# A recommender kernel's rotated copies of x, loaded from a DRAM tensor that holds each feature row once

## Chip, core and metric

The kernel runs on one core of a Trainium2 chip. The metric is the device time of one execution in microseconds (us), as the median of several runs. 

## What is computed

For each of 2048 samples, 39 embedding rows of 32 floats are looked up, one in each of 39 tables. They make x, 39 features by 32 dimensions. A first layer multiplies every feature with every other one, dimension by dimension, and sums these products with weights W1 into 128 outputs; 64 of them are "hidden", 64 are final. A second layer does the same with x and the hidden 64 (weights W2, 128 outputs). The final outputs are summed over the 32 dimensions, joined with 16 dense inputs, and go through three small dense layers.

```python
e = jnp.stack([tbl_0[ids[:, 0]], ..., tbl_38[ids[:, 38]]], axis=1)     # 2048 x 39 x 32
...
conv1 = jnp.einsum('bid,bjd,ijk->bkd', x, x, W1.reshape(39, 39, 128))
hidden1, final1 = conv1[:, :64, :], conv1[:, 64:, :]
conv2 = jnp.einsum('bid,bjd,ijk->bkd', x, hidden1, W2.reshape(39, 64, 128))
z = jnp.sum(jnp.concatenate([final1, conv2], axis=1), axis=2)
h = jnp.concatenate([z, dense_ctx], axis=1)
h = jnp.maximum(h @ W_top1 + b_top1, 0.0)
h = jnp.maximum(h @ W_top2 + b_top2, 0.0)
return h @ W_top3
```

## The kernel before

The 2048 samples are cut into 16 tiles of 128, and each tile into two chunks of 64, so there are 32 chunks. Two tiles make a pair (`pair_body`); buffers that exist twice are chosen by the tile's number u in the pair, or by the chunk's number k in the tile.

**Look-up.** GpSimd (POOL) issues one indirect DMA for each feature and tile (`look_up`, line 285): 39 to a tile, 624 in all, each fetching 128 rows of 32 floats into a column range of `emb[u]`, samples on partitions. The features are in three parts (0 to 18, 19 to 31, 32 to 38) with a semaphore each (`gathered`). Before it fills `emb[u]` again, POOL waits for the ids of the new tile, for VectorE's transpose of the old one (`xt_ready`), and for its spill (`spilled`).

**Spill.** SyncE (SP) writes `emb[u]` to a DRAM tensor `xt[u]` in which the features are rows (`spill`, line 240). A row holds one feature: for each of the two chunks, 64 samples of 32 floats, 8192 bytes. There is one DMA for each part and chunk, 64 samples by 19, 13 or 7 features, in pieces of 32 floats (128 bytes). Rows 0 to 18 are written a second time, to rows 39 to 57 (`AGAIN` is 19, the largest rotation), so `xt[u]` has 58 rows. That makes 8 DMAs a tile, and `SPILLS` counts them.

**Rotated copies.** The products of all pairs of features are made from five buffers `x_copy[v]` with 117 partitions. Each interleaves three "thirds" (g = 0, 1, 2), each of which holds all 39 features rotated by a number r: partition 3i + g holds feature (i + r) mod 39. The table of the rotations is

```python
ROTATION = [(0, 0, 0), (1, 2, 5), (4, 10, 12), (15, 19, 18)]
...
ROTATION.append((0, LEFT))
```

and `LEFT` comes out as 16. SP loads a third with one DMA of 39 rows of 8192 bytes, from row r on, which row 39 and the ones behind it make possible (`load_copies`, line 256). There are 14 thirds, so 14 DMAs a chunk and 28 a tile. The order is `LOAD_ORDER`: v = 0, 4, 1, 2, 3. Copies 0 to 3 have two buffers, used in turn by chunks; copy 4 has one. Before it loads a buffer, SP waits until VectorE has multiplied what was in it (`multiplied`).

**Order on SP.** For each tile: the spill's DMAs, each part's behind a wait for its gathers; the ids of the tile after next; then, behind a wait for `spilled[u]`, the loads of chunk 0 and of chunk 1. All of this is one queue in program order.

**Compute.** For each chunk there are 7 steps (`PRODUCTS`), and a step multiplies two copies on VectorE (DVE, `multiply`, line 558, two instructions a step) into `blocks`, a ring of four slots. Before it uses a copy for the first time, it waits for `copied` of that copy, by the count that `loads_done` gives. TensorE (PE) multiplies the blocks with the weights into `hidden` (line 309). Copy 3, the last to be loaded, is used in steps 4, 5 and 6. Behind this come, for each chunk, sorting and transposing of the hidden rows, small matrix products of x and hidden (`gram_group`, line 325), their copy by ScalarE (line 470), and for each tile the final sums and the dense layers. DVE's transpose of `emb[u]` (line 541), which lets POOL go on, stands in step 3 of a tile's first chunk. The preparation at the start loads weights with DMAs of several shapes; one of them (line 195) loads the last 113 rows of W1's hidden columns, 256 bytes each.

Of the kernel before, what the change touches and what calls it, by code (L numbers as in the profile page):

```python
# [5 lines left out]
F32 = mybir.dt.float32  # L6
# [6 lines left out]
F = 39  # L13
D = 32
# [11 lines left out]
SAMPLES = HALF * Q  # L26
SLICE = HALF * D
COLS = Q * SLICE
THIRDS = 3
# [19 lines left out]
PARTS = [slice(0, 19), slice(19, 32), slice(32, F)]  # L49
# [4 lines left out]
ROTATION = [(0, 0, 0), (1, 2, 5), (4, 10, 12), (15, 19, 18)]  # L54
# [2 lines left out]
ROTATION.append((0, LEFT))  # L57
COPIES = len(ROTATION)

AGAIN = max(r for rs in ROTATION for r in rs)  # L60
XROWS = F + AGAIN


BANKS = 2
# [8 lines left out]
def since(count, first):  # L73
    return count >= first


def build(nc, dense, ids, tables, W_top1, b_top1, W_top2, b_top2, W_top3, W1, W2,
          fold_c, identf_c, xt, y_out):
    with ExitStack() as ctx:
        def sb(name, shape, dt):  # L80
            return ctx.enter_context(nc.sbuf_tensor(name, shape, dt))

        def sem(name):
            return ctx.enter_context(nc.semaphore(name))

        ids_tile = [sb(f"ids_tile{u}", [P, F], I32) for u in range(2)]
        emb = [sb(f"emb{u}", [P, F * D], F32) for u in range(NEMB)]
        gst = [sb(f"gst{u}", [P, PLACES, GS], F32) for u in range(2)]
        x_copy = [[sb(f"x_copy{u}_{s}", [ROWS, COLS], F32) for s in range(2 if u < 4 else 1)] for u in range(COPIES)]
# [61 lines left out]
        spilled = [sem(f"spilled{u}") for u in range(2)]  # L151
        copied = [[sem(f"copied{u}_{s}") for s in range(len(x_copy[u]))] for u in range(COPIES)]
# [20 lines left out]
        ids_t = ids.rearrange("(t p) f -> t p f", p=P)  # L173
        block = ctx.enter_context(nc.Block())

        SPILLS = 2 * (len(PARTS) + 1)
        N_GROUPS = len(GROUPS)
        PAIRS_A_CHUNK = STEPS * BANKS

        def pairs_done(chunk, t, bank):  # L180

            return PAIRS_A_CHUNK * chunk + BANKS * t + bank + 1

        def loads_done(u, tile, k):

            return 16 * len(ROTATION[u]) * (tile + 1 if len(x_copy[u]) == 2 else 2 * tile + k + 1)

        @block.sync
        def _(sp):
            sp.dma_start(ids_tile[0][:, :], ids_t[0]).then_inc(ids_loaded[0], 16)  # L190
            sp.dma_start(ids_tile[1][:, :], ids_t[1]).then_inc(ids_loaded[1], 16)
            sp.wait_ge(zeroed, 1)
            w1_hid = W1[0:(W1T - 1) * P, 0:HID].rearrange("(t p) k -> p t k", p=P)
            sp.dma_start(w1_in[:, 0:W1T - 1, :], w1_hid).then_inc(w1_loaded, 16)
            sp.dma_start(w1_in[0:W1LAST, W1T - 1, :], W1[(W1T - 1) * P:F * F, 0:HID]).then_inc(w1_loaded, 16)
            sp.dma_start(fold, fold_c).then_inc(fold_loaded, 16)
            sp.dma_start(identf[:, :], identf_c).then_inc(consts_loaded, 16)
            sp.dma_start(dense_in[:, :, :], dense.rearrange("(t p) c -> p t c", p=P)).then_inc(consts_loaded, 16)

            sp.wait_ge(zeroed, 4)  # L200
            sp.dma_start(w_fin2[:, 0:FH - 1, :],
                         W2[0:(FH - 1) * P, :].rearrange("(h p) n -> p h n", p=P)).then_inc(fin_loaded, 16)
            sp.dma_start(w_fin2[0:HID, FH - 1, :], W2[(FH - 1) * P:F * HID, :]).then_inc(fin_loaded, 16)
            w1_fin = W1[:, HID:HID + FIN1].rearrange("(i j) k -> j i k", j=F)
            for c in range(4):
                rows = slice(c * SLOT, (c + 1) * SLOT)
                top = slice(c * SLOT, c * SLOT + TOP)
                n = len(range(c, F, 4))
                n_top = len(range(c, TOP, 4))
                sp.dma_start(w_fin1[rows, 0:n, :], w1_fin[0:SLOT, c::4, :]).then_inc(fin_loaded, 16)  # L210
                sp.dma_start(w_fin1[top, F1A:F1A + n_top, :],
                             w1_fin[SLOT:F, SLOT + c::4, :]).then_inc(fin_loaded, 16)
                sp.dma_start(w_swapped[rows, 0:n_top, :],
                             w1_fin[SLOT + c::4, 0:SLOT, :].rearrange("i j k -> j i k")).then_inc(fin_loaded, 16)
            with nc.allow_non_contiguous_dma(reason="a few hundred words"):
                sp.dma_start(wt3[:, :], W_top3.rearrange("(m p) n -> p (m n)", p=P)).then_inc(mlp_loaded, 16)
                sp.dma_start(bias1[:, :], b_top1.rearrange("(m p) -> p m", p=P)).then_inc(mlp_loaded, 16)
                sp.dma_start(bias2[:, :], b_top2.rearrange("(m p) -> p m", p=P)).then_inc(mlp_loaded, 16)
            sp.dma_start(wt1a[:, :], W_top1[FIN1:FIN1 + CONV2, :]).then_inc(mlp_loaded, 16)
            sp.dma_start(wt1b[0:FIN1, :], W_top1[0:FIN1, :]).then_inc(mlp_loaded, 16)  # L220
            sp.dma_start(wt1b[FIN1:FIN1 + DENSE, :],
                         W_top1[FIN1 + CONV2:FIN1 + CONV2 + DENSE, :]).then_inc(mlp_loaded, 16)
            sp.dma_start(wt2[:, :, :], W_top2.rearrange("(m p) n -> p m n", p=P)).then_inc(mlp_loaded, 16)

            def spill(p, u):

                tile = 2 * p + u
                if since(tile, 2):
                    for v in range(COPIES):
                        for k in range(2):  # L230
                            if k or len(x_copy[v]) == 2:
                                sp.wait_ge(copied[v][k % len(x_copy[v])], loads_done(v, tile - 2, k))
                for s, part in enumerate(PARTS):
                    sp.wait_ge(gathered[u][s], 16 * (part.stop - part.start) * (p + 1))
                    runs = [(part.start, part.stop, part.start)]
                    if s == 0:
                        runs.append((0, AGAIN, F))
                    for first, end, row in runs:
                        for h in range(2):
                            sp.dma_start(  # L240
                                xt[u, row:row + end - first, h, :].rearrange("f (s d) -> s f d", d=D),
                                emb[u][h::2, first * D:end * D].rearrange("s (f d) -> s f d", d=D),
                            ).then_inc(spilled[u], 16)

            def load_copies(p, u, k):
                chunk = 4 * p + 2 * u + k
                if k == 0:
                    sp.wait_ge(spilled[u], 16 * SPILLS * (p + 1))
                for v in LOAD_ORDER:
                    ahead = len(x_copy[v])  # L250
                    if since(chunk, ahead):
                        sp.wait_ge(multiplied, pairs_done(chunk - ahead, COPY_USES[v][-1], BANKS - 1))
                    elif v == 4 and chunk == 0:
                        sp.wait_ge(cleared, 2)
                    for g, r in enumerate(ROTATION[v]):
                        sp.dma_start(x_copy[v][k % ahead][g::THIRDS, :],  # L256
                                     xt[u, r:r + F, k, :]).then_inc(copied[v][k % ahead], 16)

            def next_ids(p, u):
                sp.wait_ge(gathered[u][len(PARTS) - 1], 16 * (PARTS[-1].stop - PARTS[-1].start) * (p + 1))  # L260
                sp.dma_start(ids_tile[u][:, :], ids_t[bass.ds(2 * p + 2 + u, 1)].rearrange("o p f -> (o p) f")
                             ).then_inc(ids_loaded[u], 16)

            def pair_body(p, last_pair):
                for u in range(2):
                    spill(p, u)
                    if not last_pair:
                        next_ids(p, u)
                    for k in range(2):
                        load_copies(p, u, k)  # L270

            pair_body(0, False)
            for p in range(1, PAIRS - 1):
                pair_body(p, False)
            pair_body(PAIRS - 1, True)
            sp.wait_ge(y_ready, 1)
            sp.dma_start(y_out.rearrange("(t p) c -> t (p c)", p=P), y_row[:, :]).then_inc(stored, 16)
            sp.wait_ge(stored, 16)

        @block.gpsimd  # L280
        def _(pool):
            def look_up(u):
                for f in range(F):
                    s = [part.start <= f < part.stop for part in PARTS].index(True)
                    pool.indirect_dma_start(  # L285
                        out=emb[u][:, f * D:(f + 1) * D], out_offset=None, in_=tables[f],
                        in_offset=bass.IndirectOffsetOnAxis(ap=ids_tile[u][:, f:f + 1], axis=0),
                    ).then_inc(gathered[u][s], 16)
# [4 lines left out]
            for p in range(PAIRS - 1):  # L293
                for u in range(2):
                    pool.wait_ge(ids_loaded[u], 16 * (p + 2))
                    pool.wait_ge(xt_ready, 2 * p + u + 1)
                    pool.wait_ge(spilled[u], 16 * SPILLS * (p + 1))
                    look_up(u)
# [389 lines left out]
```

## Time and profile before

| | |
|---|---|
| median of 3 runs | 1051.84 us (1049.38 to 1052.94) |
| the profiled execution: its time | 1052.88 us |
| its span on the core | 1051.1 us |
| busy: PE, DVE, ACT, POOL | 802.5, 627.5, 565.9, 747.6 us |
| mean granted TensorE clock | 0.911 of full speed |
| DMA | 174624 packets, 175.76 MB, mean 167 GB/s |

The span runs from the first to the last instruction on the core; the time of the execution has 1.8 us more around it. Busy time of an engine is what its instructions took, without waits. The share of the DMA is the mean busy share of 16 DMA engines: one engine alone that is always busy shows as 0.0625, and short packets can overlap on an engine, so that the share can pass 1.

### The profile page before, as it was taken

How to read it: one execution, taken by the hardware profiler on the slowest of the kernel's cores; microseconds unless marked ns; L12 is line 12 of the kernel's file. 1: busy time of each engine (PE TensorE's matmuls, PEld its weight loads, DVE VectorE, ACT ScalarE, POOL GpSimd, SP SyncE). 2: the span in 40 equal slices, each digit the busy share in tenths (PEclk: the TensorE clock that was granted, in tenths of full speed). 3: DMA queues.
4: the chain of work that ended last, by engine and by line, in shares of the span. 5: the costliest groups of instructions: out<-in, count | busy, mean ns of one | idle time of the engine just before them, and what ended most of it. 6: DMA issues, size and time to landing. Idle time of an engine off the chain costs nothing.

```text
span 1051.1 us, 13261 instructions
## 1 busy us (share of the span) xinstructions
PE 802.5 (76%) x4685; PEld 455.1 (43%) x4685; DVE 627.5 (60%) x625; ACT 565.9 (54%) x1521; POOL 747.6 (71%) x628
## 2 busy tenths in 40 slices
PE   4026489696978779797988789697979989796986
PEld 3001235253544535353544536353544536353565
DVE  3329285674848376674838485674838584865720
ACT  0003636375766727575756737475755757474772
POOL 6778788877878788787878788887877787860000
PEclk9559798898999989998989989998988989898988
DMA  7468483848767385848667484848768584848200
GB/s 204 80 168 224 114 262 73 272 103 220 176 184 208 91 243 122 257 109 227 173 172 221 118 259 88 266 95 225 172 166 220 137 255 106 248 90 273 66 1 1
DMA packets 174624, 175.76 MB, mean 167 GB/s; under 512 B 145439, under 2 KB 156143, under 8 KB 156959
## 3 DMA queue, kind: packets, MB, share of 16 engines
q1 hardware_dynamic: 154591, 164.66, 56.0%
q0 software_dynamic: 19968, 10.26, 6.2%
q8 instruction: 37, 0.61, 0.2%
q14 instruction: 28, 0.23, 0.1%
HBM read 159.63 MB, written 15.21 MB: 166 GB/s over the span
## 4 chain that ended last, share of the span: by engine, by line
POOL 58%; issue 16%; DMA 8%; PE 6%; DVE 5%; SPq 4%; ACT 3%; POOLq 0%; ACTq 0%; DVEq 0%
POOL emb L285 58%; DMA x_copy<-xt 5%; SPq L256 4%; DVE blocks L558 3%; PE gram L325 2%; ACT arena L470 2%; PE hidden L309 2%; DMA emb<-in_tbl,ids_tile 1%; DMA xt<-emb 1%; PE fin L340 1%; DVE gst L541 1%; DVE gst L568 1%; ACT xdiag L456 0%; PE fin L364 0%; SPq L240 0%
## 5 line engine op out<-in xcount | busy, mean ns | idle before, releaser
L285 POOL DMA_INDIRECT emb<-in_tbl,ids_tile x624 | 747.4, 1198 | 192.0 <-issue 188.9
L558 DVE TENSOR_TENSOR blocks<-x_copy 117x1024 f32<-117x1024 f32 x416 | 483.9, 1218 | 357.1 <-DMA x_copy<-xt 251.2
L309 PE MATMUL hidden<-blocks,w_pairs 117*64 117x512 f32 x1792 | 463.8, 649 | 153.0 <-DVE blocks L558 151.1
L470 ACT ACTIVATE arena<-gram 32x240 f32<-32x240 f32 (+5 forms) x960 | 301.3, 314 | 367.4 <-PE gram L325 356.6
L309 PEld LDWEIGHTS hidden<-blocks,w_pairs 117*64 117x64 f32 x1792 | 134.9, 144 | 409.3 <-issue 243.3
L325 PE MATMUL gram<-xdiag,gst 128*103 128x156 f32 x1024 | 170.0, 317 | 65.3 <-DVE gst L568 58.8
L325 PEld LDWEIGHTS gram<-xdiag,gst 128*103 128x103 f32 x1024 | 143.8, 178 | 146.8 <-DVE gst L568 89.2
L456 ACT ACTIVATE xdiag<-gst 32x468 f32<-32x468 f32 (+1 forms) x256 | 119.3, 466 | 3.8
L340 PE MATMUL fin<-arena,w_fin 128*128 128x128 f32 x640 | 80.6, 284 | 2.6 <-ACT arena L470 2.6
L340 PEld LDWEIGHTS fin<-arena,w_fin 128*128 128x128 f32 x640 | 78.7, 201 | 2.7 <-ACT arena L470 2.7
L439 ACT ACTIVATE hid_high<-hidden 32x512 f32<-32x512 f32 x128 | 75.2, 587 | 1.9
L456 ACT ACT_TABLE_LOAD x1 | 1.3, 1283 | 92.2 <-DVE gst L541 92.2
L558 DVE TENSOR_TENSOR blocks<-x_copy,x_copy 117x1024 f32<-117x1024 f32 x32 | 38.0, 1227 | 3.8 <-PE hidden L309 3.8
L541 DVE STREAM_TRANSPOSE gst<-emb 128x1248 f32<-128x1248 f32 x16 | 39.5, 2469 | 0.0
L364 PE MATMUL fin<-act,wt 128*128 128x128 f32 x256 | 32.7, 281 | 8.8 <-ACT act L491 8.8
L445 ACT ACTIVATE hidden<-hidden 32x512 f32<-32x512 f32 x64 | 36.2, 566 | 1.4
L364 PEld LDWEIGHTS fin<-act,wt 128*128 128x128 f32 x256 | 29.8, 192 | 12.6 <-ACT act L491 12.6
L345 PE MATMUL fin<-arena,w_fin 128*64 128x128 f32 x384 | 30.9, 279 | 0.0
L568 DVE STREAM_TRANSPOSE gst<-hid_high 128x512 f32<-128x512 f32 x32 | 22.6, 707 | 8.0 <-ACT hid_high L439 8.0
L355 PE MATMUL misc<-z_conv,wt1a 128*128 128x128 f32 x128 | 25.5, 281 | 1.1 <-DVE z_rest L576 1.1
L345 PEld LDWEIGHTS fin<-arena,w_fin 128*64 128x64 f32 x384 | 23.4, 136 | 4.7 <-issue 2.8
L356 PE MATMUL misc<-z_rest,wt1b 80*128 80x128 f32 x128 | 25.2, 279 | 0.0
(40 smaller groups left out, 169.1 us busy)
## 6 DMA issues: line engine op xcount, KB each, us to landing
x_copy<-xt SPq DMA_DIRECT2D x448, 312.0 KB
emb<-in_tbl,ids_tile POOLq DMA_INDIRECT x624, 2.5
xt<-emb SPq DMA_DIRECT2D x64, 152.0 KB, 7.5
xt<-emb SPq DMA_DIRECT2D x32, 104.0 KB, 2.6
arena<-in_fold SPq DMA_DIRECT2D x1, 2688.0 KB, 11.1
xt<-emb SPq DMA_DIRECT2D x32, 56.0 KB, 2.1
wt<-in_W_top SPq DMA_DIRECT2D x1, 512.0 KB, 4.3
arena<-in_L_rec_W SPq DMA_DIRECT2D x1, 352.0 KB
```

What stands on the lines that cost most here:

```text
L256: sp.dma_start(x_copy[v][k % ahead][g::THIRDS, :], xt[u, r:r + F, k, :]).then_inc(copied[v][k % ahead], 16)
L285: pool.indirect_dma_start(out=emb[u][:, f * D:(f + 1) * D], out_offset=None, in_=tables[f], in_offset=bass.IndirectOffsetOnAxis(ap=ids_til ...
L309: mm = nc.tensor.matmul(hidden[64 * c:64 * c + 64, k % 2, bank, :], w_pairs[0:ROWS, t, bank * HALF_HID:bank * HALF_HID + HID], blocks[0:RO ...
L325: mm = nc.tensor.matmul(gram[0:GS, bank, r * GM:(r + 1) * GM], gst[k // 2][:, 2 * place + k % 2, 0:GS], xdiag[:, place, :], start=True, st ...
L340: mm = nc.tensor.matmul(fin_conv2, w_fin2[:, n, :], gram2[:, n, cols], start=(n == 0), stop=(n == FH - 1))
L345: mm = nc.tensor.matmul(fin_final1[64 * c:64 * c + 64, :], w_fin1[:, h, :], gram1[:, h, cols], start=(h < 2), stop=(h >= F1 - 2))
L364: mm = nc.tensor.matmul(outs2[:, m, :], wt2[:, c, m * P:(m + 1) * P], act1[:, c, :], start=(c == 0), stop=(c == T1 // P - 1))
L439: op = nc.scalar.activation(hid_high[32 * q:32 * q + 32, :], hidden[32 * other:32 * other + 32, k % 2, bank, :], ACT.Copy)
L456: op = nc.scalar.activation(xdiag[rows, places, q * F:(q + 1) * F], gst[k // 2][rows, 2 * places.start + k % 2:2 * places.stop:2, HID:GS], ...
L470: op = nc.scalar.activation(out[:, :, col:col + 2 * n].rearrange("p h (u b) -> p h u b", u=2), g[rows, i], ACT.Copy)
L541: nc.vector.transpose(gst[u][:, :, HID:GS].rearrange("p r f -> p f r"), emb[u][:, :].rearrange("p (f d) -> p f d", d=D)).then_inc(xt_ready, 1)
L558: nc.vector.tensor_tensor(blocks[0:ROWS, at:at + 2, :], two_slices(x_copy[u][k % len(x_copy[u])], bank), two_slices(x_copy[v][k % len(x_co ...
```

## The change

The DRAM tensor `xt[u]` gets 39 rows in place of 58, and rows 0 to 18 are spilled once: 6 spill DMAs a tile in place of 8. A third with rotation r over 0 is loaded by two DMAs: features r to 38 into its first 39 − r places, then features 0 to r − 1 into its last r places. Thirds without rotation (three of copy 0, one of copy 4) stay one DMA of 39 rows. `RUNS` lists the runs of each third, and `loads_done` counts them.

```diff
--- before.py
+++ after.py
@@ -57,8 +57,7 @@
 ROTATION.append((0, LEFT))
 COPIES = len(ROTATION)
 
-AGAIN = max(r for rs in ROTATION for r in rs)
-XROWS = F + AGAIN
+RUNS = [[[(0, F - r, r), (F - r, F, 0)] if r else [(0, F, 0)] for r in rs] for rs in ROTATION]
 
 
 BANKS = 2
@@ -173,7 +172,7 @@
         ids_t = ids.rearrange("(t p) f -> t p f", p=P)
         block = ctx.enter_context(nc.Block())
 
-        SPILLS = 2 * (len(PARTS) + 1)
+        SPILLS = 2 * len(PARTS)
         N_GROUPS = len(GROUPS)
         PAIRS_A_CHUNK = STEPS * BANKS
 
@@ -183,7 +182,7 @@
 
         def loads_done(u, tile, k):
 
-            return 16 * len(ROTATION[u]) * (tile + 1 if len(x_copy[u]) == 2 else 2 * tile + k + 1)
+            return 16 * sum(map(len, RUNS[u])) * (tile + 1 if len(x_copy[u]) == 2 else 2 * tile + k + 1)
 
         @block.sync
         def _(sp):
@@ -232,15 +231,11 @@
                                 sp.wait_ge(copied[v][k % len(x_copy[v])], loads_done(v, tile - 2, k))
                 for s, part in enumerate(PARTS):
                     sp.wait_ge(gathered[u][s], 16 * (part.stop - part.start) * (p + 1))
-                    runs = [(part.start, part.stop, part.start)]
-                    if s == 0:
-                        runs.append((0, AGAIN, F))
-                    for first, end, row in runs:
-                        for h in range(2):
-                            sp.dma_start(
-                                xt[u, row:row + end - first, h, :].rearrange("f (s d) -> s f d", d=D),
-                                emb[u][h::2, first * D:end * D].rearrange("s (f d) -> s f d", d=D),
-                            ).then_inc(spilled[u], 16)
+                    for h in range(2):
+                        sp.dma_start(
+                            xt[u, part, h, :].rearrange("f (s d) -> s f d", d=D),
+                            emb[u][h::2, part.start * D:part.stop * D].rearrange("s (f d) -> s f d", d=D),
+                        ).then_inc(spilled[u], 16)
 
             def load_copies(p, u, k):
                 chunk = 4 * p + 2 * u + k
@@ -252,9 +247,10 @@
                         sp.wait_ge(multiplied, pairs_done(chunk - ahead, COPY_USES[v][-1], BANKS - 1))
                     elif v == 4 and chunk == 0:
                         sp.wait_ge(cleared, 2)
-                    for g, r in enumerate(ROTATION[v]):
-                        sp.dma_start(x_copy[v][k % ahead][g::THIRDS, :],
-                                     xt[u, r:r + F, k, :]).then_inc(copied[v][k % ahead], 16)
+                    for g, runs in enumerate(RUNS[v]):
+                        for first, end, row in runs:
+                            sp.dma_start(x_copy[v][k % ahead][THIRDS * first + g:THIRDS * (end - 1) + g + 1:THIRDS, :],
+                                         xt[u, row:row + end - first, k, :]).then_inc(copied[v][k % ahead], 16)
 
             def next_ids(p, u):
                 sp.wait_ge(gathered[u][len(PARTS) - 1], 16 * (PARTS[-1].stop - PARTS[-1].start) * (p + 1))
@@ -679,7 +675,7 @@
     d = {n: nc.dram_tensor(n, a.shape, mybir.dt.from_np(a.dtype), kind="ExternalInput").ap()
          for n, a in arrays.items()}
     y = nc.dram_tensor("out_y", (B, 1), F32, kind="ExternalOutput").ap()
-    xt = nc.dram_tensor("xt", (2, XROWS, 2, SAMPLES * D), F32, kind="Internal").ap()
+    xt = nc.dram_tensor("xt", (2, F, 2, SAMPLES * D), F32, kind="Internal").ap()
     build(nc, d["in_dense_ctx"], d["in_ids"], [d[f"in_tbl_{f}"] for f in range(F)], d["in_W_top1"], d["in_b_top1"],
           d["in_W_top2"], d["in_b_top2"], d["in_W_top3"], d["in_L0_rec_W1"], d["in_L0_rec_W2"],
           d["in_fold"], d["in_identf"], xt, y)
```

SP's queue before, from the first tile's spill to the end of its loads (`xt<-emb` is the spill, `x_copy_0` and `x_copy_1` are the buffers of the two chunks, 39x2048 is rows by floats):

```order
L240 DMA xt<-emb 64x19x32 x4
L240 DMA xt<-emb 64x13x32 x2
L240 DMA xt<-emb 64x7x32 x2
L261 DMA ids_tile<-in_ids 128x39
L256 DMA x_copy_0<-xt 39x2048 x14
L256 DMA x_copy_1<-xt 39x2048 x3
L256 DMA x_copy_0<-xt 39x2048 x2
L256 DMA x_copy_1<-xt 39x2048 x9
```

The loads all have 39 rows.

SP's queue after the change, from the same place on:

```order
L235 DMA xt<-emb 64x19x32 x2
L235 DMA xt<-emb 64x13x32 x2
L235 DMA xt<-emb 64x7x32 x2
L257 DMA ids_tile<-in_ids 128x39
L252 DMA x_copy_0<-xt 39x2048 x4
L252 DMA x_copy_0<-xt 23x2048
L252 DMA x_copy_0<-xt 16x2048
L252 DMA x_copy_0<-xt 38x2048
L252 DMA x_copy_0<-xt 1x2048
L252 DMA x_copy_0<-xt 37x2048
L252 DMA x_copy_0<-xt 2x2048
L252 DMA x_copy_0<-xt 34x2048
```

The spill has two DMAs fewer, and behind the four thirds without rotation the loads come in pairs of runs with 39 rows together.

The same queue, the next rows:

```order
L252 DMA x_copy_0<-xt 5x2048
L252 DMA x_copy_0<-xt 35x2048
L252 DMA x_copy_0<-xt 4x2048
L252 DMA x_copy_0<-xt 29x2048
L252 DMA x_copy_0<-xt 10x2048
L252 DMA x_copy_0<-xt 27x2048
L252 DMA x_copy_0<-xt 12x2048
L252 DMA x_copy_0<-xt 24x2048
L252 DMA x_copy_0<-xt 15x2048
L252 DMA x_copy_0<-xt 20x2048
L252 DMA x_copy_0<-xt 19x2048
L252 DMA x_copy_0<-xt 21x2048
```

Here the other runs of copies 1, 2 and 3 follow; a run of 18 rows closes the chunk, which has 24 loads, and the second chunk's loads have the same shapes.

## Rows read from the trace of the kernel before

**Rows 1.** The page, span and busy time of each engine

```profile
span 1051.1 us, 13261 instructions
...
PE 802.5 (76%) x4685; PEld 455.1 (43%) x4685; DVE 627.5 (60%) x625; ACT 565.9 (54%) x1521; POOL 747.6 (71%) x628
```

**Rows 2.** The page, DMA queues (packets, MB, share of 16 engines) and issues

```profile
q1 hardware_dynamic: 154591, 164.66, 56.0%
q0 software_dynamic: 19968, 10.26, 6.2%
...
x_copy<-xt SPq DMA_DIRECT2D x448, 312.0 KB
...
xt<-emb SPq DMA_DIRECT2D x64, 152.0 KB, 7.5
```

**Rows 3.** Groups by line, costliest (busy us, mean ns | idle before, releasers)

```profile
L285 POOL DMA_INDIRECT emb<-in_tbl,ids_tile x624 | 747.4, 1198 | 192.0 <-issue 188.9 <-DMA ids_tile<-in_ids 2.2 <-DVE gst L541 0.9
```

**Rows 4.** The chain that ended last, by engine, share of the span

```profile
POOL 58%; issue 16%; DMA 8%; PE 6%; DVE 5%; SPq 4%; ACT 3%; POOLq 0%; ACTq 0%; DVEq 0%
```

**Rows 5.** Pieces of that chain near 114 us (start us, us, what)

```profile
114.17 2.28 DMA emb<-in_tbl,ids_tile
...
151.70 2.40 DVE gst L541
154.18 1.78 POOL emb L285
```

**Rows 6.** DMA queues, 951 to 972 us (packets, MB, share of 16 engines)

```profile
q1 hardware_dynamic: 923, 5.68, 82.5%
```

**Rows 7.** DMA queues, 3.5 to 4.2 us

```profile
q1 hardware_dynamic: 790, 0.20, 126.9%
```

**Rows 8.** DMA queues, 5.70 to 6.05 us

```profile
q1 hardware_dynamic: 25, 0.01, 8.0%
```

**Rows 9.** SP, in order of time (start us, us, engine, line, out<-in, count)

```profile
2.15 0.59 SPq L195 DMA_DIRECT2D arena<-in_L_rec_W  x1
...
59.63 21.80 SPq L256 DMA_DIRECT2D x_copy<-xt  x28
...
116.47 1.25 SPq L240 DMA_DIRECT2D xt<-emb  x2
...
119.58 22.21 SPq L256 DMA_DIRECT2D x_copy<-xt  x28
```

**Rows 10.** DMA queues, 979.5 to 980.2 us

```profile
q1 hardware_dynamic: 5, 0.02, 5.8%
```

**Rows 11.** Windows (busy us and instructions of each engine, clock, DMA share, GB/s)

```profile
7.00:10.00 3.00, 0.00 (x0) 0.00 (x0) 2.90 (x4) 0.00 (x0) 2.39 (x3) 1.00 0.92 393
...
119.00:121.00 2.00, 0.00 (x0) 0.00 (x0) 0.00 (x0) 1.96 (x4) 1.52 (x2) 1.00 0.16 31
...
126.00:131.00 5.00, 0.00 (x0) 0.00 (x0) 0.78 (x1) 0.75 (x3) 3.78 (x5) 0.50 0.91 248
```

**Rows 12.** DMA queues, 100 to 113 us

```profile
q1 hardware_dynamic: 6169, 0.87, 41.8%
q0 software_dynamic: 334, 0.17, 7.3%
```

**Rows 13.** Line 256, duration of an issue in ns, min/median/max

```profile
L256 SPq DMA_DIRECT2D x_copy<-xt x448: 720/729/1258, 59.6 to 964.9; - x150
```

**Rows 14.** DVE, last chunk, in order of time

```profile
992.66 2.32 DVE L558 TENSOR_TENSOR blocks<-x_copy 117x1024 f32<-117x1024 f32 x2
998.25 4.63 DVE L558 TENSOR_TENSOR blocks<-x_copy 117x1024 f32<-117x1024 f32 x4 [3.28 <-PE hidden L309]
```

## The prediction

> **What bounds the kernel now.** I read the page first. POOL has 747.6 us of busy time in a span of 1051.1 [rows 1], less than PE's 802.5, but the share of an engine does not say who sets the pace. DMA comes next: the loads are 448 transfers of 312 KB, the hardware queue they run on is busy for 56.0% of 16 engines' span and the gathers' queue for 6.2% [rows 2]; no limit, as an average. The groups by line tell more: POOL's 624 look-ups take 747.4 us, and of its idle time 188.9 us is its own issue and 0.9 us a wait for DVE [rows 3]. So POOL goes from one look-up to the next all the way: (747.4 + 188.9) / 624 = 1.50 us each, 39 of them 58.5 us a tile, 16 tiles 936 us, and some 110 us of the last tile's work behind them. The chain that ended last agrees, with 58% POOL and 16% issue [rows 4]. The way from a tile's last gather (114.17 us) over spill, loads and first products to the transpose that lets POOL refill the buffer, and POOL's next look-up at 154.18, takes 40.0 us [rows 5]. POOL works on the other tile's 58.5 us meanwhile, so in the steady state this way has 18.5 us to spare.
>
> **On how many DMA engines a transfer runs.** This decides the case, and an average hides it. From 951 to 972 us POOL is idle and SP has loads of 39 rows queued up, yet the queue is busy for 82.5% of 16 engines, that is 13.2 [rows 6]. 39 = 3 × 13. Two transfers of W1 with the same packets of 256 bytes show the rest. While the one with 128 partitions runs, 790 packets pass in 0.70 us, at 126.9% (packets overlap on an engine) [rows 7]. Of the other, with 113 rows, 25 packets in 0.35 us, at 8.0%, are all that runs from 5.70 to 6.05 us [rows 8]; SP gave it out at 2.15 [rows 9], behind the first. 1129 packets a us against 71, and 126.9 against 8.0: a ratio of 16 to 1. So 128 rows ran on 16 engines, 39 on 13, and 113, a prime, on one. Rounding up (3 rows an engine) would explain 39 but give 113 rows 15 engines. I take the largest number up to 16 that divides the rows. And since several loads of 39 rows are queued at 951 to 972 and the share still stays at 13, each used the same 13; I conclude that all sets begin at the same engine, and call it the first.
>
> The Trainium skill, page "DMA: Bandwidth & Descriptors", section "Why a DMA increments its semaphore by 16 and not by 1", states this as a rule: the largest count up to 16 that divides the slowest dimension of both sides, on the lowest-numbered engines for DMAs from SP. The trace agrees at 16, 13 and 1; that a set of one is the first of the thirteen no row shows. With the rule's second half the sum is the one below, without it rival B.
>
> **The change, part by part.**
>
> *Rows on the first engine.* Before, a chunk gives it 14 × 3 = 42 rows of 8192 bytes. After, by dividing: 39 rows on 13 engines, four times, 12 rows. The long runs: 38 rows on 2 engines 19, 37 on one 37, 34 on 2 17, 35 on 7 5, 29 on one 29, 27 on 9 3, 24 on 12 2, 20 on 10 2, 21 on 7 3, 23 on one 23: 140. The short runs: 1, 2, 5, 4, 10, 12, 15 and 16 rows give one row each, 18 rows on 9 give 2, and 19, a prime, 19: 29. Together 181, against 71 or so on the second engine and 30 to 40 on the others.
>
> *A row's time.* With 13 engines at work: 82.5% × 16 × 21 us / 693 rows (5.68 MB) = 0.40 us [rows 6]. Alone: the last two rows of the last tile's loads and three tiny packets take 5.8% × 16 × 0.70 = 0.65 us [rows 10], so up to 0.32 a row. Large packets at the start move 393 GB/s over 0.92 × 16 engines [rows 11], 26.7 GB/s an engine or 0.307 us a row. I take 0.31 for a row alone. About 42 rows meet the other engines' work as before (0.40), the other 139 run almost alone: 42 × 0.40 + 139 × 0.31 = 59.9 us a chunk, **119.8 us a tile**. The ends are 111.1 (0.307 throughout) and 144.8 (0.40 throughout).
>
> *Why the first engine's queue sets the pace.* Loads wait for products of two chunks before, done long ago, so SP always has the next one to give, and no chunk is complete without the first engine. Only at a tile's start does it run dry: the spill's packets stand behind the old loads, and the new loads wait for `spilled`.
>
> *The spill.* It falls from 464 to 312 packets of 128 bytes an engine and tile. One takes 41.8% × 16 × 13 us / 6169 = 14.1 ns [rows 12], so 4.4 us stay, 2.1 us go. From the last spill's issue at 116.47 to the first load's at 119.58 are 3.1 us [rows 9], and to the load's data about 1.5 more (the DMA share of 119 to 121 us is still 0.16 [rows 11]): 4.6 us. A tile's start costs 9.0 us, 15 times 135 us.
>
> *The gathers* share the engine: 78 packets a tile of 6.2% × 16 × 1051.1 / 19968 = 52 ns [rows 2] are 4.1 us, for 14 tiles 57 us. At the low end nothing, if they slip between loads.
>
> *SP's issues.* 48 loads, 6 spills and the ids make 55 a tile in place of 37, at 0.73 us [rows 13] 40 us of the new 133. Hidden; nothing else waits on SP. If SP blocks because the first engine's ring is full, that engine has work, so it costs nothing either.
>
> *What is covered.* POOL's 58.5 us a tile, DVE's 39 and PE's 50 (busy times / 16 [rows 1]) fit into 133. While PE waits its clock falls: it stands at 0.50, the 1.2 GHz level, after PE had nothing to do [rows 11]. Even twice its 50 us would fit.
>
> *Start and end.* The first load's data come at 59.63 + 1.5 = 61 us [rows 9]. After the last row lands, steps 4 to 6 of chunk 31 remain, six multiplies of 1.2 us, and from their end at 1002.88 [rows 14] to 1051.1 are 48.2: 55 us, and 5 for a lower clock.
>
> **Sum.** 61 + 16 × 119.8 (1917) + 135 + 57 + 60 = 2230 us of span, 2232 with the 1.8 us around it. The profiled execution (1052.9) is 0.1% over the median, so I say **2230**. Ends: 61 + 1778 + 66 (tile starts at the spill's 4.4) + 55 = 1960, and 61 + 2317 + 135 + 57 + 60 = 2630.
>
> **Rivals.**
>
> **A. Runs are spread evenly, whatever their length, and it is not slower.** If each engine gets 546 / 16 = 34 rows a chunk, a tile's loads take 27 us where they took 34, and POOL's 58.5 us stay the bound. It decides at 58.5 − 9.0 − 4.1 = 45 us of rows a tile, 57 rows a chunk on the fullest engine. The removed copies stand in the first part's spill, ahead of the last part, off the way; only the last tile's first five loads (copies 0 and 4, 1.2 us each on 13 engines) gain, a fifth of 6 us. 1050 to 1053 us. For it speaks only that the 113 rows were one transfer of small packets; against it the 82.5%. 6%, of it 2 faster, 3 the same, 1 slower.
>
> **B. One engine a run, but not always the same one.** Then a 37-row run takes 37 × 0.31 = 11.5 us on its engine, where a load took 3 rows, 1.2 us. A tile's first chunk comes up to 20 us later, POOL's slack of 18.5 is about used up, and the last tile adds 15 to 30: 1065 to 1120 us. Against it: the 13 engines did not move on from load to load. 5%.
>
> **C. The row stays at 0.40 us** even when the engine is alone, if rows are slow for a reason of their own. The upper end, 2630 us. Against it rows 10 and 11. 5%.
>
> **Numbers.** 84% for the forecast, 5 for C, 5 for B, 6 for A. What a measurement can tell from no change is about 0.3%, 3 us. Faster 2%, same 3%, slower 95%. The range, 1960 to 2630, takes the forecast's bounds and C, 89% together, and leaves out A and B.
>
> **What would show it.** Right: a page whose DMA row stands at 1 to 4 tenths over the span in place of 8; long stretches in which the queue's share is 6 to 9% with 8 KB packets, about 26 GB/s; DVE's wait for `x_copy` at well over 1000 us; POOL idle for more than half a tile; a tile each 130 us or so; PE's clock near 0.5 for long stretches. Wrong: shares of 80% and more in the load stretches (A), several engines busy with a span near 1100 (B), or a period set by SP's issues.

## The result and the profile after

The changed kernel takes 2.03 times as long: 2134.25 us (2130.15 to 2138.29, 10 runs) against 1051.91 for the kernel before, measured beside it; ratio 2.0317 with a 95% interval of 2.0268 to 2.0366. The forecast was 2230, range 1960 to 2630.

The page of the changed kernel, lines that answer to [rows 1 to 4]:

```profile
span 2134.4 us, 13549 instructions
...
PE 931.7 (44%) x4685; PEld 494.5 (23%) x4685; DVE 632.1 (30%) x625; ACT 565.8 (27%) x1521; POOL 643.2 (30%) x628
...
PEclk7566666667666676766676666676676667677669
DMA  5313232232323323232232223223232332212210
...
q1 hardware_dynamic: 115071, 159.67, 24.2%
q0 software_dynamic: 19968, 10.26, 3.2%
...
SPq 48%; DMA 37%; DVE 5%; PE 4%; issue 2%; POOL 2%; ACT 1%; DVEq 0%; ACTq 0%
SPq L252 40%; DMA x_copy<-xt 36%; SPq L235 8%; DVE blocks L554 4%; POOL emb L281 2%; PE gram L321 2%; PE fin L336 1%; DMA xt<-emb 1%; PE hidden L305 1%; ACT arena L466 1%; DVE gst L564 0%; PE misc L367 0%; DMA emb<-in_tbl,ids_tile 0%; ACT hid_high L435 0%; ACT xdiag L452 0%
...
L281 POOL DMA_INDIRECT emb<-in_tbl,ids_tile x624 | 643.0, 1030 | 1189.2 <-DVE gst L537 971.4
```

Bytes and packets fell (154591 to 115071 on the loads' and spills' queue), and that queue's share went from 56.0% to 24.2% while the time doubled. So the DMA engines together have far more room than before, yet the chain that ended last is loads (`x_copy<-xt` 36%) and SP's issues of them (line 252, 40%); POOL went from 58% to 2%.

Who waited for whom:

```profile
DVE blocks L554 <- DMA x_copy<-xt: 1410.2, 125, 35.9
...
POOL emb L281 <- DVE gst L537: 971.4, 13, 76.2
POOL emb L281 <- issue: 215.6, 610, 30.0
```

DVE stands idle for the copies for two thirds of the span. POOL, which before had waited 0.9 us for DVE, now waits 971.4: it is no longer the pace.

SP in order of time (start, us, engine, line, out<-in, count):

```profile
59.31 101.40 SPq L252 DMA_DIRECT2D x_copy<-xt  x48
160.76 24.79 SPq L235 DMA_DIRECT2D xt<-emb  x6
185.59 0.62 SPq L257 DMA_DIRECT2D ids_tile<-in_ids  x1
187.36 100.50 SPq L252 DMA_DIRECT2D x_copy<-xt  x48
...
1932.12 23.96 SPq L235 DMA_DIRECT2D xt<-emb  x6
1957.65 97.95 SPq L252 DMA_DIRECT2D x_copy<-xt  x48
```

From the first tile's first load to the last tile's are 1957.65 − 59.31 = 1898.3 us, **126.6 us a tile** where it was 58.5. The 48 loads of a tile take SP 98 to 101 us, 2.0 to 2.1 us each on average. Before, an issue took 0.73 us in the median and 1.26 at most [rows 13]. Now the median is 0.80 (duration of an issue in ns, min/median/max):

```profile
L252 SPq DMA_DIRECT2D x_copy<-xt x768: 432/802/10166, 59.3 to 2053.8; - x192
```

So most issues take about as long as before, and some more than ten times as long; what stretches them is looked into below.

One engine at work, seen in the DMA queues from 120 to 130 us (line of shares in tenths, packets, queue):

```profile
DMA  1001011100000000000000000000000000000000
...
DMA packets 45, 0.30 MB, mean 30 GB/s; under 512 B 8, under 2 KB 8, under 8 KB 8
...
q1 hardware_dynamic: 45, 0.30, 7.6%
```

37 packets of 8 KB (45 less the 8 short ones) pass in 10 us at 7.6% of 16 engines, 1.2 engines, 30 GB/s. The digits 1 (10% and more, over 1.6 engines) stand at the start of the stretch, where a second engine has rows too. From 125 to 130 us it is one engine:

```profile
DMA packets 20, 0.13 MB, mean 26 GB/s; under 512 B 4, under 2 KB 4, under 8 KB 4
...
q1 hardware_dynamic: 20, 0.13, 6.3%
```

16 packets of 8 KB in 5 us, 0.31 us each, at 6.3% of 16 engines, 1.0 engine. All this time SP is in one issue: that of a load of two rows, begun at 121.42 us, takes it 10.08 us.

A tile's start, DMA queues from 183 to 189 us:

```profile
DMA  2100000399999999999920989541200000000009
...
DMA packets 3004, 0.47 MB, mean 79 GB/s; under 512 B 2957, under 2 KB 2996, under 8 KB 2996
...
q1 hardware_dynamic: 2921, 0.43, 46.0%
```

Read the shares from left to right, 0.15 us a digit: the old loads have ended, the spill's 128-byte packets fill all engines for some 3 us, and after 1.5 us of nothing the first packets of 8 KB come in the last digit. Of the 3004 packets of these 6 us only 8 have 8 KB or more.

The last steps on DVE:

```profile
2077.86 2.36 DVE L554 TENSOR_TENSOR blocks<-x_copy 117x1024 f32<-117x1024 f32 x2 [3.15 <-DMA x_copy<-xt]
2082.54 4.63 DVE L554 TENSOR_TENSOR blocks<-x_copy 117x1024 f32<-117x1024 f32 x4 [2.32 <-PE hidden L305]
```

DVE has the last copy at 2077.86, so it is taken to land at 2077.8; 56.6 us remain to the end of the span.

### The profile page after: what moved, and what is told of

Same layout as the page of the kernel before. It is cut to its first block, busy times and chain, and to the rows that moved or that the text cites. A ratio compares the mean times of both kernels' runs of the same rounds, so it can differ in the third digit from the quotient of the medians.

```text
span 2134.4 us, 13549 instructions
## 1 busy us (share of the span) xinstructions
PE 931.7 (44%) x4685; PEld 494.5 (23%) x4685; DVE 632.1 (30%) x625; ACT 565.8 (27%) x1521; POOL 643.2 (30%) x628
## 3 DMA queue, kind: packets, MB, share of 16 engines
q1 hardware_dynamic: 115071, 159.67, 24.2%
## 4 chain that ended last, share of the span: by engine, by line
SPq 48%; DMA 37%; DVE 5%; PE 4%; issue 2%; POOL 2%; ACT 1%; DVEq 0%; ACTq 0%
SPq L252 40%; DMA x_copy<-xt 36%; SPq L235 8%; DVE blocks L554 4%; POOL emb L281 2%; PE gram L321 2%; PE fin L336 1%; DMA xt<-emb 1%; PE hidden L305 1%; ACT arena L466 1%; DVE gst L564 0%; PE misc L367 0%; DMA emb<-in_tbl,ids_tile 0%; ACT hid_high L435 0%; ACT xdiag L452 0%
## 5 line engine op out<-in xcount | busy, mean ns | idle before, releaser
L305 PE MATMUL hidden<-blocks,w_pairs 117*64 117x512 f32 x1792 | 565.5, 767 | 1122.6 <-DVE blocks L554 1122.0
L281 POOL DMA_INDIRECT emb<-in_tbl,ids_tile x624 | 643.0, 1030 | 1189.2 <-DVE gst L537 971.4
L305 PEld LDWEIGHTS hidden<-blocks,w_pairs 117*64 117x64 f32 x1792 | 146.7, 161 | 1447.6 <-DVE blocks L554 1194.8
L321 PE MATMUL gram<-xdiag,gst 128*103 128x156 f32 x1024 | 192.5, 346 | 36.5 <-DVE gst L564 29.8
L321 PEld LDWEIGHTS gram<-xdiag,gst 128*103 128x103 f32 x1024 | 164.4, 199 | 139.1 <-DVE gst L564 81.4
L336 PE MATMUL fin<-arena,w_fin 128*128 128x128 f32 x640 | 86.0, 296 | 2.6 <-ACT arena L466 2.6
L336 PEld LDWEIGHTS fin<-arena,w_fin 128*128 128x128 f32 x640 | 85.6, 215 | 2.7 <-ACT arena L466 2.7
L360 PE MATMUL fin<-act,wt 128*128 128x128 f32 x256 | 32.7, 281 | 21.8 <-ACT act L487 21.8
```

What stands on the lines that cost most here:

```text
L281: pool.indirect_dma_start(out=emb[u][:, f * D:(f + 1) * D], out_offset=None, in_=tables[f], in_offset=bass.IndirectOffsetOnAxis(ap=ids_til ...
L305: mm = nc.tensor.matmul(hidden[64 * c:64 * c + 64, k % 2, bank, :], w_pairs[0:ROWS, t, bank * HALF_HID:bank * HALF_HID + HID], blocks[0:RO ...
L321: mm = nc.tensor.matmul(gram[0:GS, bank, r * GM:(r + 1) * GM], gst[k // 2][:, 2 * place + k % 2, 0:GS], xdiag[:, place, :], start=True, st ...
L336: mm = nc.tensor.matmul(fin_conv2, w_fin2[:, n, :], gram2[:, n, cols], start=(n == 0), stop=(n == FH - 1))
L360: mm = nc.tensor.matmul(outs2[:, m, :], wt2[:, c, m * P:(m + 1) * P], act1[:, c, :], start=(c == 0), stop=(c == T1 // P - 1))
```

## The experiments

The names below are those of the runs. First come four kernels to tell the total of rows on the first engine from the number of loads.

**cut_all.** Six lengths of run are cut once more:

```diff
+CUT = {38: 32, 37: 32, 34: 32, 29: 28, 23: 16, 19: 16}
+RUNS = [[[(s, s + n, row + s - first) for first, end, row in third
+          for s, n in ([(first, CUT[end - first]), (first + CUT[end - first], end - first - CUT[end - first])]
+                       if end - first in CUT else [(first, end - first)])] for third in copy] for copy in RUNS]
```

> The changed kernel with six lengths of run cut once more (38 into 32 + 6, 37 into 32 + 5, 34 into 32 + 2, 29 into 28 + 1, 23 into 16 + 7, 19 into 16 + 3): 30 loads a chunk in place of 24, the same bytes, the DRAM tensor still with 39 rows. My theory (rows on the first engine decide): 53 rows a chunk in place of 181, some 50 us a tile with its start, below POOL's 58.5, so 1040 to 1060 us. Rival 1 (the number of loads, or SP's time to issue them, decides): 60 loads a tile in place of 48, so slower than the change, 2134 x 60 / 48 = 2670 us. Rival 2 (writing a third in pieces or the smaller tensor costs by itself): it stays near 2130 us.

Measured: 1053.22 us, 1.002 times the kernel before (0.9995 to 1.0045). With a quarter more loads than the change, and the same bytes, all of the loss is gone. Its SP shows 60 loads in 42 us, 0.70 each, and the look-ups are without waits again:

```profile
59.01 42.03 SPq L256 DMA_DIRECT2D x_copy<-xt  x60
101.09 14.64 SPq L239 DMA_DIRECT2D xt<-emb  x6
117.61 41.81 SPq L256 DMA_DIRECT2D x_copy<-xt  x60
```

```profile
POOL emb L285 <- issue: 189.0, 620, 0.3
...
POOL emb L285 <- DVE gst L541: 0.9, 3, 0.3
```

So the changed kernel's 2.1 us an issue is no price of issuing: SP was held up. The 10.08 us of one issue, during which one engine worked, point to that engine's backlog; no view shows the queue itself. Both rivals fall.

**cut_single** and **cut_two** use the same lines with fewer lengths in the table:

```diff
-CUT = {38: 32, 37: 32, 34: 32, 29: 28, 23: 16, 19: 16}
+CUT = {37: 32, 29: 28, 23: 16, 19: 16}
...
+CUT = {37: 32, 19: 16}
```

> Only the four lengths that go to one engine (37, 29, 23, 19) are cut; 38 and 34 rows stay whole, on two engines. My theory: 12 + 71 = 83 rows a chunk on the first engine, of them 42 at 0.40 us and 41 at 0.305 (what the changed kernel's last tile shows: 118.2 us for 362 rows): 58.6 us a tile and 8 us for its start and gathers, over POOL's 58.5. 61 + 16 x 58.6 + 15 x 6 + 14 x 2 + 57 = 1174 us, 1120 to 1230. If the sets of one engine began elsewhere than the sets of two, the 38 and 34 rows would not have been on the queue that sets the pace, and cutting all of the single ones would leave 12 + 51 + 20 = 83 or fewer too, but the change itself would then have had at most 116 rows and 1500 us.

> Only 37 and 19 are cut. My theory: 130 rows a chunk on the first engine: 2 x (42 x 0.40 + 88 x 0.305) = 87.3 us a tile; 61 + 16 x 87.3 + 90 + 28 + 57 = 1633 us, 1560 to 1700, so the time falls on a line with the rows between cut_single and the change. A rival in which the number of loads counts (26 a chunk here, 28 and 30 in the other two) has no reason for such steps.

Measured: 1230.2 us (ratio 1.1695, 1.1655 to 1.1735) and 1646.58 us (1.5678, 1.5613 to 1.5744). cut_two is in its range; cut_single is 0.2 us over the upper end of its own and 56 us over its sum. A tile takes 69.5 us there by SP's loads instead of the 66.6 of the sum (58.6 and 8):

```profile
130.25 45.96 SPq L256 DMA_DIRECT2D x_copy<-xt  x56
...
199.79 46.02 SPq L256 DMA_DIRECT2D x_copy<-xt  x56
...
269.28 46.93 SPq L256 DMA_DIRECT2D x_copy<-xt  x56
```

With 83 rows on the first engine, dividing gives 81 to the second, so the extra rows are not alone at work, and 0.305 us for them was too little. With 130 against 77 it fits (1633 against 1646.58). The packet records point the same way: over all engines a packet of 8 KB took 0.408 us in the median before, 0.371 in cut_single, 0.320 in cut_two and 0.312 in the change.

**one_split** goes back to the kernel before and splits one third of the 14 (`load_copies` goes through `RUNS` as in the change), where the theory expected to see nothing:

```diff
+SPLIT = (19,)
+RUNS = [[[(0, F - r, r), (F - r, F, F)] if r in SPLIT else [(0, F, r)] for r in rs] for rs in ROTATION]
...
-return 16 * len(ROTATION[u]) * (
+return 16 * sum(map(len, RUNS[u])) * (
```

> The kernel before, with 58 rows and 8 spills, but the third with rotation 19 is loaded as 20 + 19 rows: 15 loads a chunk, 60 rows on the first engine, 19 of them from one transfer. My theory: 2 x (42 x 0.40 + 18 x 0.305) + 8 = 53 us a tile, still under POOL's 58.5, so no change: 1040 to 1060 us. Rival (a transfer on a single engine delays each tile, whatever the total): some 6 us more a tile at the start of its products, 1060 to 1150 us.

Measured: 1065.21 us, ratio 1.0143 (1.0111 to 1.0175). The expectation missed, and the rival's range holds it. SP's waits in the kernel before, in cut_all and in one_split, a fence each (line, waited for: us in total, times, longest):

```profile
SPq L240 <- DMA emb<-in_tbl,ids_tile: 226.9, 34, 14.1
```

```profile
SPq L239 <- DMA emb<-in_tbl,ids_tile: 104.2, 25, 16.6
```

```profile
SPq L242 <- DMA emb<-in_tbl,ids_tile: 38.0, 12, 14.4
```

Where SP waits for the gathers ahead of a spill, the loads are in time for POOL. This reserve was 226.9 us over the span, is 104.2 with 53 rows, and 38.0 with 60: the loads' queue has all but caught up with POOL.

POOL itself, though, does not yet wait for it in one_split (busy us, mean ns | idle before, releasers):

```profile
L288 POOL DMA_INDIRECT emb<-in_tbl,ids_tile x624 | 755.8, 1211 | 192.3 <-issue 189.9 <-DMA ids_tile<-in_ids 2.4
```

Its idle time is that of the kernel before (192.0 [rows 3]). Its look-ups are longer, 1211 ns against 1198, which makes 8.4 of the 14.1 us between the two profiled spans (1065.2 and 1051.1); the rest comes mostly behind the last look-up. Why the look-ups are longer is not shown; in the other kernels here at POOL's pace their mean lies between 1190 and 1204. So waits of POOL do not explain the 1.4%.

Whether the loss comes by the queue's rows, or because 19 rows on one engine are late, one_split can't say; two more runs were made for that.

**split_5** and **split_10** change only the table: `SPLIT = (5,)` and `SPLIT = (10,)`.

> After the miss of one_split (1.4% slower where no change was expected): the kernel before with the third of rotation 5 loaded as 34 + 5 rows, 17 rows each on two engines and one row each on five: 57 rows a chunk on the first engine, 15 loads a chunk. Theory 1 (the total on the first engine counts, and 57 to 60 rows is where it reaches POOL's pace): about as one_split or a little less, 1052 to 1065 us. Theory 2 (in one_split the 19-row transfer on one engine, the last to land of a chunk, did it): 17 rows on two engines in the middle of the chunk delay nothing, so within 3 us of the kernel before.

> The same with the third of rotation 10, as 29 + 10 rows: 69 rows a chunk on the first engine. Theory 1: 138 rows a tile by the slope between one_split (120 rows, loads of 50.5 us a tile) and cut_single (166 rows, some 64 us) are 56 us, with the tile's start of 8 us 64 against POOL's 58.5, so 15 x 5.5 = 83 us over the kernel before: 1110 to 1150 us. Theory 2: 29 rows on one engine delay by some 4 us more than 19 did, once a tile at most: 1070 to 1100 us.

Measured: 1055.14 us (1.0048, 1.002 to 1.0075) and 1144.29 us (1.0875, 1.0833 to 1.0917). split_10 is within the first theory's range and 44 us over the second's. split_5 alone would not have decided: its 4.7 us lie in the first theory's range and not far over the 3 of the second. In split_10 POOL does wait, though the profile names nothing for it: its idle time under "issue" is 273.2 us, single ones up to 10.0, where one_split has 189.9 and 0.3 at most.

```profile
POOL emb L288 <- issue: 273.2, 623, 10.0
```

The rows count; that a late single transfer adds a little of its own in one_split is not excluded.

The next runs take the change apart.

**after_again** is the change itself, as a yardstick, and **split_58** the kernel before with every third split:

> The change as it is, as the yardstick for the two runs beside it: 2134 us, 2.03 times the kernel before.

```diff
-SPLIT = (19,)
+SPLIT = range(1, F)
```

> The kernel before, with 58 rows in the DRAM tensor and 8 spills a tile, but every third with a rotation loaded in the same two runs of rows as in the change. My theory: the runs are the whole cost, and the two spills that the change saves are worth 152 packets of 14.1 ns on each DMA engine, 2.1 us a tile at the tile's start, 15 x 2.1 = 32 us: 2134 + 32 = 2166 us, 2150 to 2185. Rival: the spills lie beside the loads' tail on the other engines, so 2134 us. If the smaller tensor were to blame, this kernel would be back at 1050.

Measured: 2133.22 and 2165.87 us (ratios 2.0253, 2.0144 to 2.0362, and 2.0564, 2.0453 to 2.0674). The difference of 32.7 us is the price of the two removed spills, 2.2 us for each of 15 tile starts, where the sum had 2.1. The smaller tensor is not to blame.

**no_gathers** leaves out the look-ups behind the first two tiles, and lowers the three waits for gathers to the first pair's count:

```diff
-            for p in range(PAIRS - 1):
-                for u in range(2):
-                    pool.wait_ge(ids_loaded[u], 16 * (p + 2))
-                    pool.wait_ge(xt_ready, 2 * p + u + 1)
-                    pool.wait_ge(spilled[u], 16 * SPILLS * (p + 1))
-                    look_up(u)
...
-sp.wait_ge(gathered[u][s], 16 * (part.stop - part.start) * (p + 1))
+sp.wait_ge(gathered[u][s], 16 * (part.stop - part.start))
```

> The changed kernel without the gathers behind the first two tiles (the later tiles compute on the first two tiles' rows). What the prediction's sum had: the gathers' packets cost the first engine 4.1 us a tile, 57 us in all, so 2134 - 57 = 2077. What the trace of the change lets me think now: 120.4 us from one tile start to the next with gathers, 118.2 in the last tile without, so 14 x 2.2 = 31 us: 2103, 2090 to 2115. Rival: they slip in between for nothing, 2134.

Measured: 2104.57 us, 28.6 less than after_again, 2.0 us for each of 14 tiles. The gathers do cost something, half of what the sum had.

**other_rotations** keeps every line of the change and takes other numbers:

```diff
-ROTATION = [(0, 0, 0), (1, 2, 5), (4, 10, 12), (15, 19, 18)]
+ROTATION = [(11, 11, 27), (12, 13, 32), (15, 21, 0), (26, 30, 6)]
-ROTATION.append((0, LEFT))
+ROTATION.append((11, 11 + LEFT))
```

A third's numbers may all be moved by the same amount, since only their differences decide which features meet; so they were moved to where both runs divide well.

> The changed kernel with another table of rotations that gives the same products: (11, 11, 27), (12, 13, 32), (15, 21, 0), (26, 30, 6) and (11, 27). Runs now have 11 and 28, 12 and 27, 13 and 26, 32 and 7, 15 and 24, 18 and 21, 30 and 9, 33 and 6 rows: 27 loads a chunk, 48 rows on the first engine in place of 181. My theory: POOL's pace again, 1040 to 1055 us, with no line of the program changed but the two with the numbers. Rival (two runs to a third cost by themselves): with more loads than the change (27 against 24) over 2130 us.

Measured: 1050.88 us, ratio 1.001 (0.9985 to 1.0035). A DRAM tensor without repeated rows and thirds in two runs cost nothing that can be measured here, with no long run on one or two engines.

**spill_only** loads every third from row 0, and so leaves the runs out:

```diff
-RUNS = [[[(0, F - r, r), (F - r, F, 0)] if r else [(0, F, 0)] for r in rs] for rs in ROTATION]
+RUNS = [[[(0, F, 0)] for r in rs] for rs in ROTATION]
```

> The changed kernel with all rotations left out (every third is loaded from row 0, so the products of different features are not formed): 39 rows in the DRAM tensor, 6 spills a tile, 14 loads of 39 rows a chunk as in the kernel before. It shows what the removed spills are worth by themselves. My theory: they stand in the first part, ahead of the last part's gathers, off POOL's pace: 1045 to 1055 us, no difference from the kernel before. Rival: 2.1 us a tile come back, 1051 - 34 = 1017 us.

Measured: 1048.55 us, ratio 0.9985 (0.9967 to 1.0004). The 2.2 us a tile that the saved spills are worth on a full queue are worth nothing that can be measured where POOL sets the pace.

All of them by the rows a chunk gives to the first engine, counted by dividing:

| rows | kernel | us | ratio to before |
|---|---|---|---|
| 42 | spill_only | 1048.55 | 0.9985 |
| 48 | other_rotations | 1050.88 | 1.001 |
| 53 | cut_all | 1053.22 | 1.002 |
| 57 | split_5 | 1055.14 | 1.0048 |
| 60 | one_split | 1065.21 | 1.0143 |
| 69 | split_10 | 1144.29 | 1.0875 |
| 83 | cut_single | 1230.2 | 1.1695 |
| 130 | cut_two | 1646.58 | 1.5678 |
| 181 | the change (after_again) | 2133.22 | 2.0253 |
| 181 | split_58, 8 spills | 2165.87 | 2.0564 |

Flat to 53 rows, half a per cent at 57, then a slope. From 60 to 69 rows it is 79.1 us for 9 × 32 = 288 rows, 0.275 us each; from 83 to 130 416.4 / 1504 = 0.277; from 130 to 181 486.6 / 1632 = 0.298. (split_5, one_split and split_10 have 8 spills; from 69 to 83 the 33 us of that have to be taken off first: 118.6 / 448 = 0.265.) The number of loads, 14 to 30 a chunk, shows no part in it: the kernels with 27 and 30 are among the fastest.

## Why the prediction came out as it did

**The step that decided held.** 13 engines for 39 rows, one for a prime, and sets that share their first engine: 181 rows a chunk. Were the single runs on an engine that the sets of two do not use, the fullest would have had their 109 rows and at most its 35 of the longer sets, 144 rows; at 0.33 us a row (59.3 us for 181) that is 2 × 144 × 0.33 + 8 = 103 us a tile and not 126.6 (the expectation of cut_single puts this bound at 116 rows, too low: it left out most of the longer sets). On the second engine of the sets of two they would have met as many rows as on the first, so the times do not tell these two apart. The Trainium skill's rule ("DMA: Bandwidth & Descriptors", section "Why a DMA increments its semaphore by 16 and not by 1": the lowest-numbered engines) agrees with these times, also for sets of one, which no row had shown ahead of them; which number the shared engine has they do not show. Of the other engines the prediction said 30 to 40 rows; by dividing it is 72 on the second and 35 down to 1 on the rest, which the sum does not use.

**The sum was 96 us too high** (span 2230, measured 2134.4), and its terms were all on the high side, so that no two misses cancelled:

| term | predicted | measured | difference in all |
|---|---|---|---|
| rows, a tile | 119.8 | 118.6 (last tile, 1957.65 + 1.5 to 2077.8) | 16 × 1.2 = 19 |
| tile's start | 9.0 | 6.0 (126.6 less 118.6 and 2.0) | 15 × 3.0 = 45 |
| gathers, a tile | 4.1 | 2.0 (no_gathers) | 14 × 2.1 = 29 |
| end | 60 | 56.6 | 3 |

The largest miss is the tile's start: 4.4 us of spill packets were added to 3.1 us from the last spill's issue to the first load's, though part of those packets fall into that time; it was counted twice. The packet records have the 6.0 us too: between a tile's last row and the next tile's first lie 5.7 to 7.2 us at the 15 tile starts, most of them 5.9 to 6.1. The gathers' 52 ns a packet is how long a packet is under way; that the engine did other work in half of it would explain the 2.0 us, but no run shows it. The end took 1.6 us over the 55, where 5 had been added for a lower clock.

**A row's time** was mis-sized only where few rows are extra: 0.31 alone and 0.40 with others gave 59.9 us a chunk, the last tile 59.3. In cut_single a row took more than the 0.305 of its expectation, as said there. The table's slopes, 0.265 to 0.298 us for a further row, lie below 0.31: the bytes are the same throughout, so a row more on the first engine is one less beside it. That this makes the difference is a reading that no run tests.

**The turning point** of rival A, 57 rows a chunk, is where the table turns: 1.002 at 53, 1.0048 at 57, 1.0143 at 60; waits of POOL itself show only at 69. What A said of a kernel whose runs are spread, 1050 to 1053 us, is what other_rotations and cut_all took (1050.88 and 1053.22); a gain, which A also allowed, did not show, and no version here beat the kernel before. **Rival B** fell with the 126.6 us. **Rival C** (0.40 us a row throughout) would have been 144.8 us a tile and fell too.

**What was named as signs.** DVE's wait of 1410.2 us, POOL idle for 1189 of 2134 us, and shares of 6.3% and 7.6% with packets of 8 KB came. PE's clock is in between: 0.50, the 1.2 GHz level, where it waits most of the time (2.60 us busy from 109 to 119 us, first line below), 0.99, close to the 2.4 GHz level, where it works more (5.52 us from 189 to 199, second line), 5 to 7 tenths in all slices of the page but the last, and a mean of 0.687.

```profile
109.00:119.00 10.00, 2.60 (x6) 0.72 (x8) 3.88 (x4) 0.00 (x0) 0.00 (x0) 0.50 0.13 46
...
189.00:199.00 10.00, 5.52 (x29) 2.51 (x28) 1.33 (x2) 9.03 (x20) 0.00 (x0) 0.99 0.48 158
```

SP's 40% of the chain looks like a bound by its issues, which had been named as a sign of being wrong; cut_all settles that it is not.

## What to carry to other kernels

Count the rows of every DMA shape that a change makes, and for each the engines it will run on; then add up the rows of the fullest engine, not the bytes. Odd leftovers of a split (37, 29, 23, 19) can cost more than all they save, while splits at 32 + 7, 26 + 13 or 28 + 11 cost nothing that other_rotations could measure. A DMA share that fell while the time grew, with single issues that took more than ten times as long, was the sign of one full engine here.

## What had not been expected of the hardware

SP's issue of a load took 2.1 us on average (101.40 us for 48) where it took 0.70 to 0.79 in cut_all (42.03 us for 60) and in the kernel before (22.21 for 28 [rows 9]). Single issues took up to 10.17 us, and in the one at 121.42 us SP stood still while one engine worked (6.3% of 16): the backlog of one engine holds up the issue of loads that would use others too. POOL's look-ups became shorter, 1030 ns on average against 1198 [rows 3], while DVE was busy for 30% of the span in place of 60%; no run here tells DVE's part from that of the DMA traffic.
